# A cross-attention and mixture-of-experts kernel: block 0's values by eight products, the context split in halves, the lo parts of Q and K made by VectorE, and block 14's last group moved into routing

## The chip, the cores and the metric

One core of a Trainium2 chip runs the kernel. The core has five engines with instruction queues of their own: TensorE (PE in the profile; its loads of stationary operands are PEld), VectorE (DVE), ScalarE (ACT), GpSimd (POOL) and SyncE (SP), which here issues most of the transfers. They wait for one another by semaphores. The metric is the device time of one execution in microseconds, as a median of several.

## The reference, cut to what matters

```python
def attn(q, k, v, Wq, bq, Wk, bk, Wv, bv, Wo, bo):     # q: layernorm(x); k, v: ctx
    Q = (q @ Wq.T + bq).reshape(bs, sl, H, HD)         # H = 16, HD = 64
    K = (k @ Wk.T + bk).reshape(bs, sl, H, HD)
    V = (v @ Wv.T + bv).reshape(bs, sl, H, HD)
    weight = softmax(einsum('bshd,bsgd->bshg', Q, K))  # per token, head against head
    return einsum('bshg,bsgd->bshd', weight, V).reshape(bs, sl, nf) @ Wo.T + bo
def ffn(x, w_gate, w_shared_up, w_shared_down, w_up, w_down):
    ...                                                # shared expert, and top 6 of 64 experts
x = x + tanh(g_xattn) * attn(layernorm(x), ctx, ctx, ...)
x = x + tanh(g_ffn) * ffn(layernorm(x), ...)
```

There are 4096 tokens of 1024 values. The attention is inside one token: its 16 heads of Q against its 16 heads of K, and the 16 x 16 weights over its 16 heads of V.

## The kernel before, in words

**Numbers.** An fp32 matrix is split into an fp16 hi part (by ACT, a copy) and an fp16 lo part (what the hi part leaves; weights are multiplied by 64 first). A product is three matmuls, hi by hi, hi by lo and lo by hi, that add up in the same PSUM bank.

**Value phase** (`value_phase`). V = ctx Wv for 16 blocks of 256 tokens, `block_of(i)` being (i + 1) mod 16. Each block is done in Strassen-Winograd form: seven products `A11, S2, A12, S3, S1, A22, S4`, each over four chunks of 128 rows, three matmuls of 512 columns per chunk, so 84 matmuls. The moving sums (S1 to S4, by POOL, `add_up`) are made for each block; the weights of the seven products are made once at the front: `v_stage` holds the rows of Wv as they land, `t_w` their sums and differences (POOL, and DVE's `move_first`, the line with `t_w<-v_stage`), and `split_vw(k, group)` makes the hi parts on ACT and the lo parts on DVE. Group 0 is the first rows' first half, group 1 and 3 are made from `t_w`, group 2 is the second rows, which stand in both halves of the columns. DVE drains the banks (`drain`), `move_u3` and `split_v` on POOL and ACT finish a block's outputs, and SP stores them to HBM (`v_dram`). The chunks of Wq and Wk are split in the same phase (`weights_at`).

**Attention phase** (`attention_phase`). One step per block b, in 16 units n; `project(b, n)` is 24 matmuls of 256 columns, from `ct` (the split context) for n >= 8 and from the normalized x. At even n DVE's `keep` drains a pair of units into `whole`; ACT's `split_qk` makes the hi part of the 128x512 pair and POOL's `split_qk` the lo part (L829), in `qk`'s order, which is strided. The block before is attended meanwhile, in four groups i of 32 x 2 tokens. `due(b, n, lag)` says which group is due in unit n: group i begins at unit 1 + 4i and each link of its chain comes a unit later. The links are `scores` (PE), `extract` (ACT), `mask_scores` (POOL), `maxima` (DVE), `lower` (POOL), `exps` (ACT), `inverses` (DVE), `divide` (POOL), `turn_probs` (DVE, L1037), `split_probs` hi (ACT, L920) and lo (DVE, L1044, four operations), `weigh` (PE, L1141, 24 matmuls with the values that SP loaded from `v_dram`), `keep_attn` (ACT, L932) and `store` (SP). Group 3 of a block thus ends in the next step: its `weigh` stands in unit 2. The context of block b + 1 is loaded at the start of step b and split at the start of step b + 1 (`split_ctx`, ACT and then POOL, 128x2048). x of the next block is normalized and split in units 3 to 12. In the steps 12 to 14 some weights of the later phases are split (`JOBS_OF`); in the last step, 15, the units 8 to 15 split the eight chunks of Wo (`split_wo`, ACT and DVE L1015), and the groups of block 14 are spaced by three units instead of four (`is_last`), so that all of them end within the step.

**Routing phase** (`routing_phase`). 32 tiles of 128 tokens: `project(t, half)` by Wo, the second layernorm, the gate, the shared expert. The groups of block 15 (`LAST`) are attended between the first tiles' products, in an order written out by hand in each engine's `first`, `step_0` and `step_1`. Then follow the 64 experts.

**Order.** Each engine runs its own instruction list in order, written out by hand, and waits for semaphores' counts; no planner is involved. In the units the order of the calls within `step` is the order on that engine. For example, on DVE in a unit:

```python
for a, i in due(b, n, SPLIT):
    split_probs(a, i)
if n % 2 == 0 and n >= 2:
    keep(b, n // 2 - 1)
if not more and 0 <= n - WO_SPLIT < KC:
    split_wo(n - WO_SPLIT)
```

## Time and profile before

| what | us |
|---|---|
| median of 3 runs (lowest, highest) | 3068.11 (3065.52, 3072.16) |
| the profiled execution, its own time | 3070.6 |
| its span | 3068.7 |
| PE busy in the span | 2905.8 (95%) |
| DVE, POOL, ACT busy | 2194.7 (72%), 1838.3 (60%), 1452.5 (47%) |

The time of an execution is 1.9 us longer than the span of its instructions. Times in the rows below are microseconds from the span's start. In the profile the value phase lasts until about 330 us, the attention steps until about 1224 us (the last of them, step 15, from about 1140 us), routing from there on, with the experts behind it. A timeline's row is start, duration, engine, line, operation, output <- inputs, shapes and count; where a row has a count above 1 the duration is that of all of them, and the bracket gives the idle time before it and what ended it.

### The profile page before, as it was taken

The page shows a single profiled execution, that of the slowest core. Times are in us where ns is not written, and L with a number is a line of the kernel's source. Part 1 is how long each engine was busy: PE and PEld are TensorE (multiplying, and loading weights), DVE is VectorE, ACT ScalarE, POOL GpSimd, SP SyncE. Part 2 cuts the span into 40 slices and gives each one's busy share as a digit, 9 for nine tenths or more (in the row PEclk, how much of TensorE's full clock was granted, in tenths as well). Part 3 has the DMA queues.
Part 4 walks back from the last instruction along what each step waited for, and adds up shares of the span by engine and source line. Part 5 has one row for each costly group of instructions (what it writes and reads, how often), then busy time and mean ns, then how long its engine had stood idle before and what let it go on. Part 6 is the DMA issues. An engine that isn't in the chain of part 4 may idle for free.

```text
span 3068.7 us, 77374 instructions
## 1 busy us (share of the span) xinstructions
PE 2905.8 (95%) x29440; PEld 1779.9 (58%) x29440; DVE 2194.7 (72%) x3287; ACT 1452.5 (47%) x2164; POOL 1838.3 (60%) x1600
## 2 busy tenths in 40 slices
PE   6999999999998987899999989999999999999997
PEld 2444777877787775466666556444444444444443
DVE  7876577676767765678888776777767777677774
ACT  4443356566665655311111114555555555555553
POOL 6776544545454453355555564776777767777674
PEclk9999999999999998999999999999999999999999
DMA  4553343433334335344444555899999999999996
GB/s 144 170 167 116 97 101 91 114 90 102 97 97 115 95 88 152 105 135 135 137 137 137 152 139 180 236 253 270 255 245 255 261 255 267 267 256 274 271 277 130
DMA packets 391285, 526.60 MB, mean 172 GB/s; under 512 B 238846, under 2 KB 286974, under 8 KB 382928
## 3 DMA queue, kind: packets, MB, share of 16 engines
q1 hardware_dynamic: 311248, 322.75, 34.5%
q0 software_dynamic: 79872, 201.48, 27.9%
q8 instruction: 125, 2.05, 0.3%
q14 instruction: 40, 0.33, 0.0%
HBM read 356.00 MB, written 201.79 MB: 182 GB/s over the span
## 4 chain that ended last, share of the span: by engine, by line
PE 72%; DVE 9%; issue 7%; POOL 5%; ACT 5%; DMA 2%; POOLq 0%; DVEq 0%; SPq 0%; ACTq 0%
PE eturn_ps L2381 5%; PE g_ps L2392 4%; PE v_ps L2392 4%; PE g_ps L2394 4%; PE g_ps L2393 4%; PE v_ps L2394 3%; PE v_ps L2393 3%; PE edown_ps L2411 3%; PE edown_ps L2410 3%; PE edown_ps L2409 3%; DVE whole L1008 3%; PE v_ps L514 3%; PE v_ps L516 3%; PE v_ps L515 3%; PE proj_ps L1106 3%
## 5 line engine op out<-in xcount | busy, mean ns | idle before, releaser
L2163 POOL DMA_INDIRECT out<-outs,target x252 | 399.8, 1587 | 219.5 <-ACT outs L2260 159.1
L2130 POOL DMA_INDIRECT rows<-rows_dram,index x256 | 387.5, 1514 | 118.2 <-POOL index L2126 59.6
L2282 DVE TENSOR_TENSOR ext_lo<-eturn_ps,ext_hi 128x1024 f16<-128x1024 f32 x254 | 310.6, 1223 | 200.7 <-ACT ext_hi L2217 200.3
L829 POOL TENSOR_TENSOR qk_lo<-whole,qk_hi 128x512 f16<-128x512 f32 x128 | 209.2, 1634 | 350.3 <-ACT qk_hi L901 350.3
L2217 ACT ACTIVATE ext_hi<-eturn_ps 128x1024 f16<-128x1024 f32 x254 | 260.0, 1024 | 145.0 <-PE eturn_ps L2381 144.6
L1106 PE MATMUL proj_ps<-xt,wq_wo_hi 128*128 128x256 f16 x1024 | 287.8, 281 | 9.3 <-DVE whole L1008 6.6
L1107 PE MATMUL proj_ps<-xt,wq_wo_hi 128*128 128x256 f16 x1024 | 287.1, 280 | 0.0
L1108 PE MATMUL proj_ps<-xt,wq_wo_lo 128*128 128x256 f16 x1024 | 287.0, 280 | 0.0
L1106 PE MATMUL proj_ps<-ct,wk_hi 128*128 128x256 f16 x1024 | 280.6, 274 | 0.0
L2260 ACT ACTIVATE outs<-edown_ps,weight 128x512 f32<-128x512 f32 x252 | 173.2, 688 | 226.6 <-PE edown_ps L2411 225.6
L1107 PE MATMUL proj_ps<-ct,wk_hi 128*128 128x256 f16 x1024 | 279.9, 273 | 0.0
L1108 PE MATMUL proj_ps<-ct,wk_lo 128*128 128x256 f16 x1024 | 279.9, 273 | 0.0
L1469 POOL DMA_INDIRECT table_dram<-record,entry x192 | 230.9, 1203 | 75.8 <-issue 49.3
L2354 DVE TENSOR_SCALAR outs<-edown_ps,weight 128x512 f32<-128x512 f32 x252 | 189.1, 751 | 104.4 <-PE edown_ps L2411 104.4
L1008 DVE SCALAR_TENSOR_TENSOR whole<-proj_ps,bias 64x256 f32<-64x256 f32 x512 | 215.9, 422 | 36.7 <-PE proj_ps L1108 28.2
L2277 DVE SCALAR_TENSOR_TENSOR ew_lo<-ew_in,ew_hi 128x2048 f16<-128x2048 f32 (+1 forms) x128 | 223.9, 1749 | 0.4 <-ACT ew_hi L2204 0.4
L1044 DVE TENSOR_TENSOR probs_t<-sc_t,probs_t 32x256 f16<-32x256 f32 x256 | 177.9, 695 | 55.6 <-ACT probs_t L920 52.0
L1865 PE MATMUL o_ps<-wq_wo_hi,at_hi 128*128 128x512 f16 x512 | 196.1, 383 | 13.1 <-DVE wq_wo_lo L1015 8.0
L514 PE MATMUL v_ps<-vw_hi,xo_hi 128*128 128x512 f16 x448 | 173.0, 386 | 29.5 <-DVE vw_lo L421 29.2
L2381 PEld LDWEIGHTS eturn_ps<-squares,rows 64*128 64x128 f16 x8128 | 132.8, 95 | 109.3 <-DVE ext_lo L2282 74.4
L2409 PE MATMUL edown_ps<-ew_hi,h_hi 128*128 128x512 f16 x512 | 194.1, 379 | 2.2 <-DVE h_lo L2295 2.2
L1867 PE MATMUL o_ps<-wq_wo_hi,at_lo 128*128 128x512 f16 x512 | 195.8, 382 | 0.0
(229 smaller groups left out, 7978.8 us busy)
## 6 DMA issues: line engine op xcount, KB each, us to landing
ew_in<-w_up SPq DMA_DIRECT2D x64, 1024.0 KB
ew_in<-w_down SPq DMA_DIRECT2D x64, 512.0 KB
c_in<-ctx_t SPq DMA_DIRECT2D x23, 1024.0 KB, 5.5
v_dram<-vt SPq DMA_DIRECT2D x64, 256.0 KB, 2.3
x_in<-x SPq DMA_DIRECT2D x16, 1024.0 KB, 5.2
values<-v_dram SPq DMA_DIRECT2D x32, 512.0 KB, 5.8
attn_dram<-attn SPq DMA_DIRECT2D x64, 256.0 KB, 2.2
a_in<-attn_dram SPq DMA_DIRECT2D x32, 512.0 KB, 4.4
```

The costliest lines, as they stand in the source:

```text
L514: pe.matmul(out, ch, wh, start=(k == 0), stop=False)
L1008: last = dve.scalar_tensor_tensor(kept(m, half, odd), bank_of_pair(m, half, odd), 1.0 / SCALE, bias[rows, 2 * m:2 * m + 2].unsqueeze(2).br ...
L1106: pe.matmul(out, wh, mine[:, 0, k, :], start=(k == 0), stop=False)
L1107: pe.matmul(out, wh, mine[:, 1, k, :], start=False, stop=False)
L1108: last = pe.matmul(out, wl, mine[:, 0, k, :], start=False, stop=(k == KC - 1))
L2130: pool.indirect_dma_start(out=rows[par][:, k, :], out_offset=None, in_=rows_dram, in_offset=bass.IndirectOffsetOnAxis(ap=index[:, par, k:k ...
L2163: pool.indirect_dma_start(out=out, out_offset=bass.IndirectOffsetOnAxis(ap=target[:, k:k + 1], axis=0), in_=outs_of(e)[:, k, :], in_offset ...
L2217: act.activation(by_half(xt_hi, e, k), turned_ps(e, k).rearrange("p h k t -> p k h t"), ACT.Copy).then_inc(xt_hi_made, 1)
L2282: dve.tensor_tensor(by_half(xt_lo, e, k), turned_ps(e, k).rearrange("p h k t -> p k h t"), by_half(xt_hi, e, k), ALU.subtract).then_inc(xt ...
L2381: last = pe.matmul(turned_ps(e, k)[:, h, c, :], rows[par][half, k, w * D + c * P:w * D + (c + 1) * P], squares[half], start=(w == 0), stop ...
L2392: pe.matmul(out, wh, xt_hi[par][:, c, :], start=(c == 0), stop=False)
L2409: pe.matmul(to, hh, w_hi[:, par, cols], start=True, stop=False)
```

## The change

- Block 0 of the value phase is no longer done by seven products. `plain` does the four outputs directly: for each of eight chunks of rows, four products of three matmuls (96 matmuls), from the rows as they land (`split_row`, both column halves) and the four quarters of the context (`split_plain`). POOL makes no sums for it and starts on `t_w` at once. The combined weights (groups 1 and 3) are made for block 1; on ACT and DVE the order at the front changes accordingly (rows, group 2, differences, group 1, x parts of block 1, group 3). Row 3 of Wv is loaded ahead of the second half of the context. The loads of Wq and Wk wait for block 0's four products.
- `split_ctx(b, part)` splits the context in two halves, in units 0 and 4 (`CTX_AT`), on ACT behind that unit's `split_probs` and on POOL first in the unit. The load of the next block's context, and of the first four chunks of Wo in the last step, is issued in unit 4 instead of ahead of unit 0.
- The lo parts of Q and K (`split_qk`) go from POOL to DVE: in odd units from 3 on, behind `split_probs` and ahead of the next `keep`, and once behind the last `keep`.
- The last step spaces its groups like the others. The tail of group 3 of block 14 (turn, splits, `weigh`, `keep_attn`, `store`) goes into routing's `first` and tile 0; the values of block 15 are loaded in SP's `first`, behind its last weights. The first projection of routing waits for Wo chunk by chunk. `weigh(LAST, 3)` stands behind the second half of tile 2's projection instead of ahead of it, with `shared_down(0)` behind it, and `keep_attn(LAST, 1)` ahead of `score_of` and `split_hidden`.

The diff, cut to its core:

```diff
+CTX_AT = (0, 4)
-        apart = 3 if is_last(b) else 4
-        for i in range(NP):
-            at = 1 + apart * i + lag
-            if (min(at, UNITS - 1) if is_last(b) else at) == n:
-                found.append((b.plus(-1), i))
+        found += [(b.plus(-1), i) for i in range(NP) if 1 + 4 * i + lag == n]
...
         load_v(2)
+        load_v(3)
         load_ctx(0, slice(HALF, KC), c_par_landed[0])
-        load_v(3)
         for k in range(HALF, KC):
             load_v(k)
...
     def gpsimd_program(pool, ahead):
...
-        add_up(0, (S1, S3, S2))
         for k in range(HALF):
             first, second = v_stage[:, k], v_stage[:, k + HALF]
...
-        add_up(0, (S4,))
+        add_up(1, (S1, S3, S2, S4))
...
     def vector_program(dve, ahead):
+        def split_row(k):
+            for n, (to, hi) in enumerate(((vw_lo[:, A11, k, :], vw_hi[:, A11, k, :]),
+                                          (b12[1][:, k, :], b12[0][:, k, :]))):
+                dve.wait_ge(vw_hi_made, 2 * k + n + 1)
+                dve.scalar_tensor_tensor(to, v_stage[:, k, n * 512:(n + 1) * 512], SCALE, hi,
+                                         ALU.mult, ALU.subtract).then_inc(vw_lo_made, 1)
...
+        split_plain(0)
+        split_plain(1)
         for k in range(HALF):
-            split_vw(k, 0)
+            split_row(k)
+        split_plain(2)
+        split_plain(3)
         for k in range(HALF):
+            split_vw(k, 2)
+        for k in range(HALF):
+            move_first(k)
         for k in range(HALF):
             split_vw(k, 1)
-        split_x(0, A12)
-        for k in range(HALF):
-            split_vw(k, 2)
-        after(0, A11)
-        split_x(0, S3)
-        split_x(0, S1)
-        after(0, S2)
+        split_x(1, A11)
+        split_x(1, S2)
+        split_x(1, A12)
+        dve.tensor_tensor(bias_step[:], bias_v[:, 0:512], bias_v[:, 512:D], ALU.subtract).then_inc(step_made, 1)
+        drain_plain(0)
+        drain_plain(1)
         for k in range(HALF):
             split_vw(k, 3)
-        split_x(0, A22)
-        split_x(0, S4)
+        split_x(1, S3)
+        drain_plain(2)
+        split_x(1, S1)
+        drain_plain(3)
+        split_x(1, A22)
+        split_x(1, S4)
         shared["make_mask"](dve)
...
     def tensor_program(pe):
+        def plain():
+            for k in range(KC):
+                first, row = k < HALF, k % HALF
+                for w in range(OUTS):
+                    t, c = w % 2, w // 2
+                    if w == 0 or (w == 2 and first):
+                        pe.wait_ge(vw_lo_made, 2 * k + c + 1 if first else VW_AT[2] + row + 1)
...
+                    pe.matmul(out, ch, wh, start=(k == 0), stop=False)
+                    pe.matmul(out, ch, wl, start=False, stop=False)
+                    last = pe.matmul(out, cl, wh, start=False, stop=(k == KC - 1))
...
+        plain()
+        for i in range(1, NBLK):
             for j in range(SEVEN):
                 product(i, j)
...
     def sync_program(sp, early, job):
-            if more:
-                load_ctx(b.plus(1))
-            else:
-                for m in range(4):
-                    load_wo(m)
             for n in range(UNITS):
+                if n == CTX_AT[1] and more:
+                    load_ctx(b.plus(1))
+                if n == CTX_AT[1] and not more:
+                    for m in range(4):
+                        load_wo(m)
...
     def gpsimd_program(pool, early):
-        def split_ctx(b):
-            pool.wait_ge(ct_hi_made, b.times(1, 1))
-            pool.tensor_tensor(ct[:, 1], c_in[:], ct[:, 0], ALU.subtract).then_inc(ct_made, 1)
+        def split_ctx(b, part):
+            ks = slice(part * KC // 2, (part + 1) * KC // 2)
+            pool.wait_ge(ct_hi_made, b.times(2, part + 1))
+            pool.sem_inc(apart, 1)
+            pool.tensor_tensor(ct[:, 1, ks], c_in[:, ks], ct[:, 0, ks], ALU.subtract).then_inc(ct_made, 1)
...
             for n in range(UNITS):
-                if n % 2 == 1 and n >= 3:
-                    split_qk(b, (n - 3) // 2)
+                if n in CTX_AT and not is_static(b, 0):
+                    split_ctx(b, CTX_AT.index(n))
...
-            split_qk(b, PAIRS - 1)
...
     def scalar_program(act, early, job):
         def step(b, more):
-            if not is_static(b, 0):
-                split_ctx(b)
             for n in range(UNITS):
...
                     split_probs(a, i)
+                if n in CTX_AT and not is_static(b, 0):
+                    split_ctx(b, CTX_AT.index(n))
...
     def vector_program(dve, early, job):
+        def split_qk(b, m):
+            dve.wait_ge(qk_hi_made, b.times(PAIRS, m + 1))
+            dve.tensor_tensor(part_of_qk(1, b, m), whole_pair(m), part_of_qk(0, b, m), ALU.subtract
+                              ).then_inc(qk_lo_made, 1)
...
                     split_probs(a, i)
+                if n % 2 == 1 and n >= 3:
+                    split_qk(b, (n - 3) // 2)
                 if n % 2 == 0 and n >= 2:
                     keep(b, n // 2 - 1)
...
             keep(b, PAIRS - 1)
+            split_qk(b, PAIRS - 1)
...
 def routing_phase(nc, ctx, persistent, attention, wo, x, b_o, w_gate, w_shared_up, w_shared_down, attn_dram, rows_dram,
...
             for m in range(EARLY_JOBS, len(jobs)):
                 load_job(m)
+            for half in range(2):
+                load_values(LAST, half)
...
         def first():
+            split_probs(BEFORE, NP - 1)
             extract(LAST, 0)
+            keep_attn(BEFORE, NP - 1)
             exps(LAST, 0)
...
             gate_hidden(t.plus(-1))
+            keep_attn(LAST, 1)
             score_of(t.plus(-1))
             split_hidden(t.plus(-1))
-            keep_attn(LAST, 1)
...
         def first():
+            turn_probs(BEFORE, NP - 1)
+            split_probs(BEFORE, NP - 1)
             maxima(LAST, 0)
...
+        def wo_chunk_made(c):
+            pe.wait_ge(attended["wo_lo_made"], c + 1)
...
-            pe.wait_ge(attended["wo_lo_made"], KC)
...
             if t.register is None and t.base == 0:
+                weigh(BEFORE, NP - 1)
                 scores(LAST, 0)
...
-                weigh(LAST, 3)
-            if down_it and not is_held(t.plus(-2)):
+            if down_it and not is_held(t.plus(-2)) and not (t.register is None and t.base == 2):
                 shared_down(t.plus(-2))
             project(t, 1, range(KC // 2, KC)).then_inc(o_made, 1)
+            if t.register is None and t.base == 2:
+                weigh(LAST, 3)
+                shared_down(t.plus(-2))
```

## Rows read from the trace of the kernel before

**Rows 1.** Busy time by stage: window, length, busy (count) by engine, granted clock, DMA

```profile
core 0: us, PE busy (x) PEld busy (x) DVE busy (x) ACT busy (x) POOL busy (x), PEclk, DMA share, GB/s
0.00:52.77 52.77, 23.31 (x58) 5.50 (x58) 40.12 (x29) 21.75 (x28) 36.79 (x29) 1.00 0.35 129
52.77:330.50 277.73, 277.73 (x1287) 125.81 (x1287) 213.38 (x275) 113.39 (x185) 192.52 (x141) 1.00 0.45 149
330.50:1139.80 809.30, 747.19 (x8427) 639.35 (x8426) 560.63 (x1075) 470.62 (x886) 394.34 (x363) 0.98 0.40 99
1139.80:1224.20 84.40, 61.08 (x628) 47.86 (x627) 50.26 (x83) 47.34 (x85) 32.59 (x25) 0.86 0.48 144
1224.20:1290.40 66.20, 52.12 (x583) 32.05 (x583) 42.00 (x87) 27.26 (x59) 22.82 (x33) 0.90 0.33 96
1290.40:3069.00 1778.60, 1744.33 (x18470) 929.34 (x18467) 1288.33 (x1739) 772.10 (x922) 1159.22 (x1012) 0.99 0.78 213
```

**Rows 2.** Waits of PE, 340 to 1290 us: total, times, longest

```profile
PE attn_ps L1141 <- DVE probs_t L1044: 62.7, 31, 7.4
```

**Rows 3.** Timeline of DVE, first 62 us: start, duration, operation, count

```profile
5.25 0.69 DVE L417 TENSOR_TENSOR xo_lo<-c_even,xo_hi 128x512 f16<-128x512 f32 x1 [5.25 <-ACT xo_hi L351]
...
14.22 6.76 DVE L472 TENSOR_TENSOR t_w<-v_stage 128x512 f32<-128x512 f32 x4
...
20.90 1.74 DVE L417 TENSOR_TENSOR xo_lo<-v_sums,xo_hi 128x512 f16<-128x512 f32 x1
...
22.57 6.69 DVE L421 SCALAR_TENSOR_TENSOR vw_lo<-t_w,vw_hi 128x1024 f16<-128x1024 f32 x3
...
34.33 7.93 DVE L421 SCALAR_TENSOR_TENSOR vw_lo<-v_stage,vw_hi 128x1024 f16<-128x1024 f32 x4
...
42.19 1.28 DVE L430 SCALAR_TENSOR_TENSOR v_part<-v_ps,bias_v 128x512 f32<-128x512 f32 x2
...
45.19 7.52 DVE L421 SCALAR_TENSOR_TENSOR vw_lo<-t_w,vw_hi 128x1024 f16<-128x1024 f32 x4
```

**Rows 4.** Timeline of ACT, first 40 us

```profile
9.62 0.63 ACT L363 ACTIVATE vw_hi<-v_stage 128x512 f16<-128x512 f32 x1 [0.79 <-DMA v_stage<-w_qkv]
...
12.47 0.63 ACT L363 ACTIVATE vw_hi<-v_stage 128x512 f16<-128x512 f32 x1 [2.22 <-DMA v_stage<-w_qkv]
```

**Rows 5.** Timeline of DVE, a step boundary, and one later step

```profile
703.04 4.54 DVE L1044 TENSOR_TENSOR probs_t<-sc_t,probs_t 32x256 f16<-32x256 f32 x4 [3.84 <-ACT probs_t L920]
...
717.61 1.70 DVE L1044 TENSOR_TENSOR probs_t<-sc_t,probs_t 32x256 f16<-32x256 f32 x4
...
824.99 3.08 DVE L1044 TENSOR_TENSOR probs_t<-sc_t,probs_t 32x256 f16<-32x256 f32 x4
```

**Rows 6.** Timeline of ACT, the same boundary

```profile
698.52 1.11 ACT L901 ACTIVATE qk_hi<-whole 128x512 f16<-128x512 f32 x1 [0.49 <-DVE whole L1008]
...
699.53 1.90 ACT L877 ACTIVATE ct<-c_in 128x2048 f16<-128x2048 f32 x1
```

**Rows 7.** Timeline of POOL, the same boundary

```profile
699.81 1.53 POOL L829 TENSOR_TENSOR qk_lo<-whole,qk_hi 128x512 f16<-128x512 f32 x1 [1.09 <-ACT qk_hi L901]
...
701.51 4.07 POOL L801 TENSOR_TENSOR ct<-c_in,ct 128x2048 f16<-128x2048 f32 x1 [0.17 <-ACT ct L877]
```

**Rows 8.** Busy time in a stretch behind a wait, and in one step

```profile
707.60:711.20 3.60, 3.57 (x38) 2.67 (x39) 3.45 (x9) 1.77 (x3) 0.72 (x2) 0.61 0.80 263
...
696.40:750.00 53.60, 50.80 (x579) 43.20 (x576) 38.38 (x74) 32.39 (x64) 27.07 (x25) 0.97 0.43 99
```

**Rows 9.** Timeline of PE: `weigh` at three places, and the first routing projection

```profile
707.63 0.86 PE L1141 MATMUL attn_ps<-probs_t,values 128*64 128x128 f16 x24 [2.26 <-DVE probs_t L1044]
...
721.53 0.86 PE L1141 MATMUL attn_ps<-probs_t,values 128*64 128x128 f16 x24
...
734.40 0.86 PE L1141 MATMUL attn_ps<-probs_t,values 128*64 128x128 f16 x24 [0.54 <-DVE probs_t L1044]
...
1217.44 0.61 PE L1865 MATMUL o_ps<-wq_wo_hi,at_hi 128*128 128x512 f16 x1 [8.04 <-DVE wq_wo_lo L1015]
...
1270.73 1.49 PE L1141 MATMUL attn_ps<-probs_t,values 128*64 128x128 f16 x24 [8.94 <-ACT attn L932]
```

More of the change, by code:

```diff
@@ L92 @@
 W_SLOTS = 6
-VW_PARTS = 4 * HALF
+VW_PARTS = 5 * HALF
 X_IN, X_STATS, CT_SPLIT = 10, 12, 14
 X_SPLIT = (14, 15)
-def is_last(b):
-    return b.register is None and b.base == NBLK - 1
 def due(b, n, lag):
@@ L126, in jobs_at, with products_before, sums_before, drained_before @@
     return [m for m, at in zip(jobs, JOB_AT) if at == n]
+def products_before(i):
+    return max(SEVEN * i - SEVEN + OUTS, 0)
+def sums_before(i):
+    return max(4 * (i - 1), 0)
+def drained_before(i):
+    return max(9 * i - 9 + OUTS, 0)
 def block_of(i):
@@ L150, in value_phase @@
     bias_step = at(226816, "bias_step", [P, 512], F32)
+    b12 = [at(158368 + part * 4096, f"b12_{part}", [P, HALF, 512], F16) for part in range(2)]
     whole_v = at(217760, "whole_v", [P, 2, 512], F32)
@@ L205, in bank @@
     def bank(i, j):
[L207 removed]
+        return v_ps[j if i == 0 else (SEVEN * (i - 1) + j + OUTS) % 8][:]
     DRAINS = 9
@@ L333, in gpsimd_program @@
                 split_v(i, which)
-                if which == C11:
+                if which == C11 and i >= 1:
                     move_u3(i)
@@ L782, in sync_program @@
         steps(sp, step)
-        for half in range(2):
-            load_values(Step(NBLK - 1), half)
-        return store
+        return load_values, store
     def gpsimd_program(pool, early):
@@ L836, in ahead @@
             if i == CT_SPLIT:
-                split_ctx(Step(0))
+                for part in range(2):
+                    split_ctx(Step(0), part)
         def step(b, more):
@@ L941, in ahead @@
             if (i, j) == (CT_SPLIT, 0):
-                split_ctx(Step(0))
+                for part in range(2):
+                    split_ctx(Step(0), part)
             if i in X_SPLIT and j == 2:
@@ L1427, in step @@
                 clear()
+            if t.register is None and t.base == 1:
+                store_attn(BEFORE, NP - 1)
             if t.register is None and t.base in (1, 2, 3):
@@ L1861, in tensor_program, with three @@
     def tensor_program(pe):
-        def three(to, stationary, moving, chunks, these=None):
+        def three(to, stationary, moving, chunks, these=None, ready=None):
             for c in these or range(chunks):
+                if ready is not None:
+                    ready(c)
                 pe.matmul(to, stationary(0, c), moving(0, c), start=(c == 0), stop=False)
```

195 lines of the change are left out of this document (114 added, 81 removed).

## The prediction

> **What bounds the kernel now.** I read the busy time of each engine by stage first [rows 1], because a saving is worth something only where TensorE (PE) waits. The reader is to see three kinds of stage. In the value phase from 52.77 to 330.50 us PE is busy for all of 277.73 us: 1287 matmuls, so 277.73 / 1287 = 0.2158 us each, and nothing but fewer matmuls or an earlier start helps there. The same holds from 1290.4 on (1744.33 of 1778.60 us), which the change does not touch. In between lie the three places that it does touch: the first 52.77 us, in which PE works 23.31 us; the attention steps, 809.30 us with 747.19 busy; and step 15 with the start of routing, 84.40 + 66.20 us with 61.08 + 52.12 busy, at a mean granted clock of 0.86 and 0.90. So 29.5 + 62.1 + 23.3 + 14.1 = 129 us of PE time are open there.
>
> Then the waits of PE [rows 2]: of the attention's 62.1 us almost all (62.7 us, 31 waits, up to 1290 us) is one kind, `weigh` waiting for VectorE's lo parts of the probabilities. The front of the program [rows 3] shows VectorE (DVE) busy 40.12 of 52.77 us with weight parts that the first block needs, and [rows 4] when the rows of Wv land. Last, one step boundary in detail [rows 5 to 9], and two waits at the end of step 15 [rows 9].
>
> **Part 1, block 0 by eight products.** It adds 96 - 84 = 12 matmuls, 12 x 0.2158 = 2.6 us. In return PE can start on rows as they land, and block 0 needs no sums of POOL. What is late next is block 1, which needs the combined weights that block 0 needed before, from the same DVE queue. I add up that queue. Rows of Wv: ScalarE takes rows 2 and 3 at 9.62 and 12.47 us, with half of the context landing between, so a transfer takes about 1.42 us [rows 4]; with the new order of loads row 4 lands near 13.9, ACT's hi part of 1024 takes about 1.1, and DVE starts on rows 4 to 7 near 15.0. From there [rows 3]: four lo parts 128x1024 of rows 4 to 7, 7.93; four differences t_w, 6.76; four lo parts of group 1, 4 x 6.69 / 3 = 8.92; three lo parts of x and bias_step, which is of the same kind and size, 4 x 1.74 = 6.96; two drains, 1.28; four lo parts of group 3, 7.52; S3's lo part, 0.69. The sum is 40.1, so S3 of block 1 could begin at 55.1 if POOL works beside all of it as in these rows, at 51 if POOL is done before the x parts and the last four (x's lo part is 0.69 alone and 1.74 beside POOL, [rows 3]), and at 56 if row 4 lands later; POOL now begins earlier and ends earlier, so I take 53.8. By then PE has done block 0 and three products of block 1, 96 + 36 = 132 matmuls, if it ran ahead: at the 0.40 us of the front (23.31 / 58, although the granted clock reads 1.00 there, [rows 1]) they would take 53 us and end near 60, at 0.2158 us 28.5 us. PE now has work with hardly a pause from the first row on, and I take it that its pace is up well before 54.
>
> All the value phase's matmuls are then 96 + 15 x 84 = 1356, of which 1224 remain at 53.8: 53.8 + 1224 x 0.2158 = 318.0 against 330.5. **Term A is -12.5 us** (-10 to -15).
>
> **Part 2, the context in halves and the lo parts of Q and K on DVE.** A step takes 53.60 us with PE busy 50.80 at a mean granted clock of 0.97 [rows 8], so at the full clock that work would take 49.3. At the boundary shown, group 3 of the block before waits longest. POOL's ct of 128x2048, 4.07 us [rows 7], runs at the same time as DVE's four lo parts, which take 4.54 us instead of 1.70 [rows 5], and PE waits 2.26 us [rows 9]; the following stretch has a mean granted clock of 0.61 [rows 8], below the higher level of 2.4 GHz, which costs 3.6 x 0.39 = 1.4 us more. A POOL operation of 1.5 us that arrives in the middle makes the four take 3.08 [rows 5].
>
> With halves, ACT's part before the hi parts of the probabilities (1.90 us, [rows 6]) goes behind them, but DVE now has two lo parts of Q and K ahead of the transpose of group 3, so the hi parts start when they did. POOL's first half, 4.07 / 2 = 2.03 us, then arrives in the midst of DVE's four: 1.70 + about 1.85 = 3.55 instead of 4.54, and `weigh` of group 3 comes **1.0 us earlier**, its wait falling to about 1.2, with no dip behind it.
>
> Group 0 pays. DVE's split_qk stands behind keep, and waits for ACT's hi part (1.11 us, [rows 6]) with the statistics of x and then the transpose of group 0 queued behind it, which comes about 0.8 us later (the hi part's 1.1 and the 0.7 of split_qk, less the 1.0 by which group 3 is earlier). Then the second half of the context at n = 4 meets group 0's lo parts, 3.55 instead of 1.70: they end near 717.6 + 0.8 + 3.55 = 721.95 instead of 719.3 [rows 5]. PE came to this `weigh` at 721.53 without a wait; earlier by 1.0 and by the dip's 1.4, it is there near 719.1 and waits about 2.9 us. So the wait of group 3 has gone to group 0, whose `weigh` is 0.4 us later than before; group 1, which waits 0.6 us before [rows 9], then has slack (-0.6); and a dip of 1.4 us follows about half of these waits, as it now does behind those of group 3 (+0.7). Net **+0.5 us a step**, or 54.2.
>
> The price of split_qk on DVE itself is not in the trace. The nearest row on DVE is a lo part 128x512 of fp32, 0.69 us, and 1.74 against POOL's work [rows 3]; but those read in order, and this one reads `whole` and writes with strides. ACT's hi part of the same 512 with the same strides takes 1.11, where its 2048 in order take 1.90 [rows 6]: that is over twice the time for an element. POOL's lo part takes 1.53 [rows 7]. So 0.69 to 1.5; I take 0.7, nearest the row of the same engine, type and size. Eight of them add 5.5 us to a DVE that is busy 38.4 of 53.6 us [rows 8]; what a higher price delays is group 0's chain, in which one or two of them stand.
>
> The Trainium skill, "VectorE: DVE Perf Modes", section on the TRN2 errata, gives an fp32 tensor_tensor as (N + 151) / 0.96 ns, 691 ns for 512, with no term for strides; the row of 0.69 agrees. By that rule a step stays at +0.5 us; by ACT's strided 1.11 it would be 2 x 0.4 more, about +1.3.
>
> Over some 12 steps with this boundary: **term B is +6 us**. Its lower bound: the second half finds DVE already at its fourth part and costs nothing, group 0 is on time, -2 a step, -26 over 13. The upper: each part 1.1 to 1.5 us and a dip in every step, +2, +26. SyncE's load of the context moves from the start to n = 4, ahead of nothing that is due in the step (it is needed at the next step's n = 0, some 40 us later), so it costs nothing.
>
> **Part 3, step 15 and the start of routing.** Before, 84.40 us pass from the end of step 14 to the scores of (15,0) [rows 1]; spacing 3 packs the same chains closer, PE runs at 0.86, and the first projection waits 8.04 us for the last Wo chunk [rows 9], then takes 1224.2 - 1217.44 = 6.7 us. After: spacing 4 makes step 15 like other steps, 53.6 us. DVE still has its 50.26 us of work there [rows 1], plus 5.5 of split_qk, minus about 2.2 of group (14,3), which leaves: 53.5, so it is nearly full, and the last chunk of Wo comes 2 to 5 us after the step's end. The wait chunk by chunk lets PE do seven of eight chunks before. Projection (5.2 to 6.7) and `weigh` (14,3) (0.86, [rows 9], and a wait of 2 to 3) follow: 53.6 + 3 + 6 + 3 + 0.9, plus about 2 for what slow clock is left = 68.6 us. That is **-15.8** (-13 to -21 by these; -5 if DVE decides). Its store and POOL's early work hide behind projections.
>
> Next, `weigh` (15,2) waits 8.94 us for ACT's keep_attn [rows 9]; keep_attn (15,1) now comes ahead of two operations of ACT, 1.3 us earlier, and `weigh` (15,3) is moved behind half a projection, which covers its wait of about 2: -3.7 (-1 to -6). **Term C is -19.5 us.** The loads of block 15's values behind SyncE's last weights are needed 20 us later and cost nothing.
>
> **The sum** is -12.5 + 6 - 19.5 = -26: 3070.6 - 26 = 3044.6 for the profiled execution. Its own time is 2.5 above the median of the three runs, 3068.11, so I predict 3042.
>
> **Rivals.**
> 1. *Slower: DVE becomes the bound of the steps.* split_qk at 1.5 us, with group 0's wait over 3 us and a dip in every step: +3 x 14 = +42, or 3068 - 32 + 42 = 3078. It ends on the slower side and outweighs A and C from +32 / 14 = 2.3 us a step on. For it: ACT's strided row and the missing row on DVE; against: DVE has 15 us free in a step and PE's waits are at two groups only.
> 2. *The steps gain.* The second half costs group 0 nothing and the wait of group 3 is gone: -2 x 13 = -26, or 3068 - 32 - 26 = 3010. For it: half an operation blocks half as long; against: POOL reaches both halves just as DVE begins its four.
> 3. *Block 0 gains nothing*, because DVE's queue or PE's clock at the front decides (60 us instead of 53.8 for S3): A is -6 to 0, 3048 to 3054. For it: DVE is as busy at the front as before.
> 4. *Step 15 stays bound by DVE*: C is -5, 3056.
>
> **Numbers.** My forecast 0.55 (own range 3030 to 3058), rival 1 0.10, rival 2 0.15, rival 3 0.10, rival 4 0.10. The range of 3014 to 3066 leaves out most of rival 1, the far half of rival 2 and a little more. About 0.2%, 6 us, is what a measurement of this kernel tells from no change. Faster: most of the forecast (0.52), rivals 2 (0.15), 3 (0.08) and 4 (0.07), 0.82; the same: 0.09; slower: rival 1 and the tail of B's upper bound, 0.09.
>
> **What would show it.** The value phase's last matmul at 318 instead of 330.5, and S3 of block 1 near 54. Steps of about 54.2 us; the four lo parts of groups 3 and 0 at 3.5 us each with POOL's ct of 2.0 beside them; waits of 1.2 and 3.0 us ahead of their `weigh`; split_qk on DVE at 0.7. Scores of (15,0) 68.6 us after step 14, no wait of 8 us for Wo, and from there to the projection of tile 3 about 62 us instead of 66.2. Wrong would make it above all a split_qk of over 1.1 us, or a wait of group 0 in every step that is longer than the one of group 3 was.

## The result and the profile after

The change makes the kernel slower, by a little: 3074.8 us (median of 19 runs, 3072.67 to 3082.02) against 3069.62 (19 runs, 3065.52 to 3076.44), a ratio of 1.0021, 95% interval 1.0014 to 1.0027. The prediction said 3042, 0.9 per cent faster, and its range ended at 3066. The span of the profiled execution grows from 3068.7 to 3071.6 us.

The stages of the changed kernel, cut at the same marks as [rows 1] (end of the front, last matmul of the value phase, end of step 14, scores of (15,0), projection of tile 3); columns as there:

```profile
core 0: us, PE busy (x) PEld busy (x) DVE busy (x) ACT busy (x) POOL busy (x), PEclk, DMA share, GB/s
0.00:53.30 53.30, 33.23 (x133) 13.80 (x133) 46.69 (x36) 24.69 (x32) 36.39 (x28) 0.90 0.43 158
53.30:320.10 266.80, 266.07 (x1224) 120.02 (x1224) 205.88 (x264) 110.28 (x182) 186.88 (x137) 0.99 0.43 148
320.10:1158.50 838.40, 754.61 (x8425) 644.66 (x8425) 658.72 (x1195) 473.12 (x901) 221.71 (x260) 0.96 0.38 96
1158.50:1231.80 73.30, 56.22 (x627) 45.94 (x624) 57.78 (x93) 46.33 (x82) 17.56 (x16) 0.95 0.43 141
1231.80:1295.80 64.00, 52.17 (x586) 32.30 (x583) 40.59 (x86) 28.75 (x63) 21.18 (x31) 0.90 0.48 124
1295.80:3071.60 1775.80, 1744.77 (x18470) 929.09 (x18467) 1286.91 (x1741) 771.93 (x922) 1164.18 (x1013) 0.99 0.78 214
```

Put beside [rows 1] this is the account of the whole:

| stretch | before | after | difference | predicted |
|---|---|---|---|---|
| to the value phase's last matmul | 330.5 | 320.1 | -10.4 | -12.5 |
| steps 0 to 14 | 809.3 | 838.4 | +29.1 | +6 |
| step 15 to the scores of (15,0) | 84.4 | 73.3 | -11.1 | -15.8 |
| from there to the projection of tile 3 | 66.2 | 64.0 | -2.2 | -3.7 |
| from there to the end of the span | 1778.3 | 1775.8 | -2.5 | 0 |

Two of the three terms are there, some us short. The attention steps lose more than both give. In them PE's busy time grows by 7.4 us at a mean granted clock of 0.96 instead of 0.98, and its idle time from 62.1 to 838.4 - 754.6 = 83.8 us. PE's wait for the lo parts of the probabilities was 47.4 us in the steps 0 to 14 (26 waits) and is now 73.2 us (24 waits), 25.8 us more. The line that answers to [rows 2], from 330 to 1290 us, is longer in total as well, though the wait comes less often (27 times instead of 31):

```profile
PE attn_ps L1227 <- DVE probs_t L1127: 84.6, 27, 8.7
```

A step boundary of the changed kernel shows how, beside [rows 5 to 9]. DVE's timeline (start, duration):

```profile
699.94 1.16 DVE L1093 TENSOR_TENSOR qk_lo<-whole,qk_hi 128x512 f16<-128x512 f32 x1 [0.48 <-ACT qk_hi L978]
...
704.02 1.06 DVE L1093 TENSOR_TENSOR qk_lo<-whole,qk_hi 128x512 f16<-128x512 f32 x1 [1.16 <-ACT qk_hi L978]
...
705.00 0.43 DVE L1120 STREAM_TRANSPOSE sc_t<-sc 128x256 f32<-128x256 f32 x1
...
707.19 3.63 DVE L1127 TENSOR_TENSOR probs_t<-sc_t,probs_t 32x256 f16<-32x256 f32 x4 [1.76 <-ACT probs_t L997]
...
714.79 1.06 DVE L1093 TENSOR_TENSOR qk_lo<-whole,qk_hi 128x512 f16<-128x512 f32 x1 [0.48 <-ACT qk_hi L978]
...
715.76 1.28 DVE L1059 BATCH_NORM_STATS2 stats<-x_in 128x6 f32<-128x512 f32 x2
...
720.76 0.45 DVE L1120 STREAM_TRANSPOSE sc_t<-sc 128x256 f32<-128x256 f32 x1 [1.79 <-POOL sc L905]
...
723.00 3.60 DVE L1127 TENSOR_TENSOR probs_t<-sc_t,probs_t 32x256 f16<-32x256 f32 x4
```

The lo part of Q and K (`qk_lo`) takes 1.06 to 1.16 us on DVE, not 0.7. Two of them stand at the end of the step, the second 1.16 us after a wait for ACT, and group 3's transpose behind them starts at 705.00. It could have started at 700.3, as POOL's divide shows:

```profile
699.64 0.62 POOL L905 TENSOR_TENSOR sc<-sc,rsums 128x256 f32<-128x256 f32 x1 [1.84 <-DVE rsums L1114]
...
708.41 2.12 POOL L884 TENSOR_TENSOR ct<-c_in,ct 128x1024 f16<-128x1024 f32 x1 [8.15 <-ACT ct L954]
...
720.10 0.63 POOL L905 TENSOR_TENSOR sc<-sc,rsums 128x256 f32<-128x256 f32 x1
...
724.19 2.12 POOL L884 TENSOR_TENSOR ct<-c_in,ct 128x1024 f16<-128x1024 f32 x1 [3.46 <-ACT ct L954]
```

At the next group it is the other way round: split_qk at 714.79 pushes the statistics to 715.76, POOL waits for them ahead of group 0's divide, and this comes at 720.10, although its sums were there at 714.3. Then POOL's second half (724.19, 2.12 us) falls into DVE's four lo parts, which take 3.60 us instead of 1.70. PE's `weigh` of the two groups (first two rows), and three waits of the end of step 15, which answer to [rows 9]:

```profile
710.88 0.86 PE L1227 MATMUL attn_ps<-probs_t,values 128*64 128x128 f16 x24 [1.83 <-DVE probs_t L1127]
...
726.65 1.49 PE L1227 MATMUL attn_ps<-probs_t,values 128*64 128x128 f16 x24 [3.44 <-DVE probs_t L1127]
...
1216.41 0.38 PE L1961 MATMUL o_ps<-wq_wo_hi,at_hi 128*128 128x512 f16 x1 [3.88 <-issue]
...
1230.42 1.49 PE L1227 MATMUL attn_ps<-probs_t,values 128*64 128x128 f16 x24 [8.67 <-DVE probs_t L1127]
...
1277.64 1.49 PE L1227 MATMUL attn_ps<-probs_t,values 128*64 128x128 f16 x24 [8.32 <-ACT attn L1009]
```

Ahead of the wait of 8.67 us, DVE makes the lo parts of two tiles for the projections (`at_lo`), the second of them (1219.23 to 1222.60) beside an addition of POOL, and then drains the last pair and does the last split_qk, before group 3 of block 14 can be transposed:

```profile
1215.09 1.22 DVE L1748 TENSOR_TENSOR at_lo<-a_in,at_hi 128x1024 f16<-128x1024 f32 x1
...
1219.23 3.37 DVE L1748 TENSOR_TENSOR at_lo<-a_in,at_hi 128x1024 f16<-128x1024 f32 x1
...
1225.51 1.04 DVE L1093 TENSOR_TENSOR qk_lo<-whole,qk_hi 128x512 f16<-128x512 f32 x1 [1.15 <-ACT qk_hi L978]
1226.47 0.43 DVE L1120 STREAM_TRANSPOSE sc_t<-sc 128x256 f32<-128x256 f32 x1
```

```profile
1218.19 3.33 POOL L1538 TENSOR_TENSOR rx_in<-rx_in,bo_row 128x1024 f32<-128x1024 f32 x1
```

At the boundary, PE waits 1.83 us for group 3 and 3.44 us for group 0. Behind the second wait the clock falls to the lower of its two levels (1.2 GHz) for most of the next 3.4 us, here the granted clock of the stretch as a share of the higher:

```profile
726.60:730.00 3.40, 3.35 (x35) 2.70 (x36) 2.74 (x6) 0.42 (x1) 2.11 (x2) 0.55 0.70 198
```

In steps 0 to 14 the granted clock stands at half for 61.4 us, against 37.5 before. PE's busy time, which holds what the slow clock costs, has 7.4 us of the 29; the other 21.7 us are waiting.

The front did what was forecast. DVE's groups follow one another with hardly a pause, and S3 of block 1 starts at 53.30, forecast 53.8:

```profile
14.32 8.42 DVE L478 SCALAR_TENSOR_TENSOR vw_lo<-v_stage,vw_hi 128x1024 f16<-128x1024 f32 x4 [0.42 <-ACT vw_hi L390]
...
29.36 8.90 DVE L478 SCALAR_TENSOR_TENSOR vw_lo<-t_w,vw_hi 128x1024 f16<-128x1024 f32 x4
...
46.07 6.57 DVE L478 SCALAR_TENSOR_TENSOR vw_lo<-t_w,vw_hi 128x1024 f16<-128x1024 f32 x4
...
52.56 0.68 DVE L474 TENSOR_TENSOR xo_lo<-v_sums,xo_hi 128x512 f16<-128x512 f32 x1
```

```profile
53.30 0.39 PE L573 MATMUL v_ps<-vw_hi,xo_hi 128*128 128x512 f16 x1 [3.61 <-DVE xo_lo L474]
```

### The profile page after: what moved, and what is told of

Same layout as the page of the kernel before. It is cut to its first block, busy times and chain, and to the rows that moved or that the text cites. A ratio compares the mean times of both kernels' runs of the same rounds, so it can differ in the third digit from the quotient of the medians.

```text
span 3071.6 us, 77284 instructions
## 1 busy us (share of the span) xinstructions
PE 2907.1 (95%) x29452; PEld 1785.8 (58%) x29452; DVE 2296.6 (75%) x3411; ACT 1455.1 (47%) x2181; POOL 1647.9 (54%) x1483
## 4 chain that ended last, share of the span: by engine, by line
PE 67%; DVE 9%; ACT 5%; issue 5%; POOL 4%; DMA 1%; DVEq 0%; POOLq 0%; ACTq 0%; SPq 0%
PE eturn_ps L2483 5%; PE v_ps L2494 4%; PE g_ps L2494 4%; PE v_ps L2496 4%; PE g_ps L2496 4%; PE v_ps L2495 4%; PE g_ps L2495 4%; PE proj_ps L1192 4%; PE edown_ps L2513 3%; PE edown_ps L2512 3%; PE edown_ps L2511 3%; PE proj_ps L1193 3%; PE proj_ps L1194 3%; DVE whole L1086 3%; PE o_ps L1961 3%
## 5 line engine op out<-in xcount | busy, mean ns | idle before, releaser
L2494 PE MATMUL v_ps<-ext_hi,ew_hi 128*128 128x512 f16 x512 | 195.4, 382 | 0.0
L2494 PE MATMUL g_ps<-ext_hi,ew_hi 128*128 128x512 f16 x512 | 195.4, 382 | 0.0
L1962 PE MATMUL o_ps<-wq_wo_lo,at_hi 128*128 128x512 f16 x512 | 195.1, 381 | 0.0
```

The lines of the kernel that those rows point to most:

```text
L2494: pe.matmul(out, wh, xt_hi[par][:, c, :], start=(c == 0), stop=False)
```

## The experiments

All ratios are to the kernel before, run on the same chip, with 95% intervals. e1 to e4, e5 to e8 and e9 to e12 ran on three chips, on which the kernel before took 3068.9, 3066.9 and 3071.6 us; between these groups the ratios are the better measure. "Steps" is the time from the value phase's last matmul to that of step 14, from one trace of each kernel; five kernels whose steps do their work as before (before, e4, e8, e9, e12) show 805.7 to 812.8 us, so differences below some 7 us tell nothing. In three of these (e4, e8, e12) the context is loaded in unit 4, as in the changed kernel; so that edit of the steps costs nothing that shows. The steps are worked out from PE's timeline, as is the table of groups further down.

**Both edits of the steps, undone alone and together.**

> The changed kernel with the lo parts of Q and K back on GpSimd; the context stays in halves, the value phase and the end of step 15 stay changed. Theory Q (split_qk on VectorE sets the loss: at 1.10 us instead of 0.7 it stands ahead of group 3's transpose twice, and ahead of the statistics on which GpSimd's divide of group 0 hangs): group 0's hi parts start 1.5 us or more earlier in the step, its wait of 3.7 us falls under 2, the dip of the clock behind it is gone, steps are about 53 us or less instead of 56.3, and the time is 3074.8 - 14 x 2.5 to 3.3, about 3028 to 3040. Theory H (the second half of the context sets it, because it meets group 0's lo parts and stretches them from 1.7 to 3.6 us): those lo parts stay at 3.6, PE still waits 2.5 us or more there with a dip, and the time is 3055 or more.

```diff
 # e1: gpsimd_program, step; split_qk gone from vector_program
+                if n % 2 == 1 and n >= 3:
+                    split_qk(b, (n - 3) // 2)
                 if more:
                     for t in tile_at("stats", n):
```

Measured: 3060.6 us, ratio 0.9968 (0.9956 to 0.9981); steps 824.4 instead of 838.6.

> The changed kernel with the context split whole at the start of a step, as before; split_qk stays on VectorE. Theory H: group 0's lo parts take 1.7 us again instead of 3.6, its wait loses 1.9 us and its dip; about -2 to -3 a step, 3074.8 - 28 to -42, 3033 to 3047. Theory Q: the wait moves back to group 3, whose hi parts are now behind both the two split_qk and ScalarE's whole context, so that it grows from 2.1 to 4 or 5 us; the time stays within 10 us of 3075, or gets longer.

```diff
 # e2: scalar_program and gpsimd_program, step
+            if not is_static(b, 0):
+                split_ctx(b)
             for n in range(UNITS):
-                if n in CTX_AT and not is_static(b, 0):
-                    split_ctx(b, CTX_AT.index(n))
```

Measured: 3058.3 us, 0.9963 (0.9953 to 0.9973); steps 818.2.

> The changed kernel with one edit: in a unit VectorE does split_qk after the statistics, norms and lo parts of x, instead of ahead of keep and of them. Theory Q, that the place in the queue is what costs: the statistics begin 1.5 us earlier, so GpSimd's divide and group 0's hi parts do too, the wait of 3.7 us falls to about 2.2 and most of its dips are gone: -1.5 to -2.5 a step, 3040 to 3054. If it is the price of 1.10 us alone, or theory H, the time stays within 5 us of 3075.

```diff
 # e3: vector_program, step
-                if n % 2 == 1 and n >= 3:
-                    split_qk(b, (n - 3) // 2)
                 if n % 2 == 0 and n >= 2:
                     keep(b, n // 2 - 1)
...
                         split_x(b.plus(1), t)
+                if n % 2 == 1 and n >= 3:
+                    split_qk(b, (n - 3) // 2)
```

Measured: 3061.0 us, 0.9972 (0.9962 to 0.9982); steps 823.0.

> The changed kernel with both edits of the steps undone (context whole at the start, lo parts of Q and K on GpSimd), so that only the value phase and the end of step 15 with the start of routing stay changed. All theories: the steps go back to 53.7 us, and the time is that of before less what the trace shows of the two other parts, 10.4 and 11 to 15 us: 3069.6 - 21 to -26, 3044 to 3048. If the steps' edits are not what costs, it stays near 3075.

(e4 is e1 and e2 together.) Measured: 3058.2 us, 0.9963 (0.9952 to 0.9975); steps 812.8.

Only the time of e1 falls where a theory, H, had it, and there PE waits 1.9 us for group 0, less than the 2.5 that H asked for. Each edit undone alone brings 14 to 20 us of the steps back, both together 25.8, so neither Q nor H holds by itself, and the cost of one depends on the other. The table of groups below shows how: in e1 group 0's lo parts still take 3.6 us, but PE's waits there (1.9 us) and at group 1 (2.8 us) are shorter than the one of 3.9; in e2 they take 1.7 us again and the wait stands at group 3 (2.7 us). Only with both edits does group 0 wait 3.9 us. And the run with both undone should have been 10 us faster than it was; that is taken up below.

**The place of the second half, and the engine of split_qk.**

> The changed kernel with one edit: the second half of the context is split by ScalarE in unit 2 and by GpSimd at the head of unit 3, where GpSimd is idle for some 5 us, instead of in unit 4 on top of group 0's lo parts; split_qk stays on VectorE in its place. Theory I (the two costs meet in one chain: split_qk on VectorE starts group 0's hi parts 1.7 us later, the second half stretches its lo parts by 1.9, and PE's wait passes 3.5 us with a dip of the clock behind it in every step): the lo parts take 1.7 us again, the wait falls from 3.9 to about 2, half of the dips or more are gone, steps of about 54 instead of 56.4 us, and the step part is 12 to 14 times 2 to 2.5 us shorter: 3040 to 3050. Rival (the halves cost by their place behind split_probs on ScalarE, or by the load at n = 4, not by the overlap): within 6 us of 3075.

```diff
 # e5
+CTX_HI_AT = (0, 2)    # scalar_program
+CTX_LO_AT = (0, 3)    # gpsimd_program, first in the unit
-                if n in CTX_AT and not is_static(b, 0):
-                    split_ctx(b, CTX_AT.index(n))
+                if n in CTX_LO_AT and not is_static(b, 0):
+                    split_ctx(b, CTX_LO_AT.index(n))
```

Measured: 3051.7 us, 0.9940 (0.9924 to 0.9957); steps 811.9. Theory I is borne out in its mechanism: group 0's lo parts take 1.71 us and its wait shrinks to about 1.8 us on average. The time is a little above the range given, and the time at half clock in the steps falls from 61.4 to 41.0 us, by a third where the theory had half or more.

> The same move of the second half, with the lo parts of Q and K on GpSimd (so the earlier run with GpSimd's lo parts, 3060.6, plus the move). Theory I: group 0's wait of 1.9 us there is gone, group 1's wait of 2.8 us stays (its lo parts take 3.4 us, since GpSimd's own lo part of Q and K runs beside them) and keeps its dip: about 1.5 us a step less, 3036 to 3048. Rival (the halves cost nothing once split_qk is on GpSimd): 3058 to 3063.

(e6 is e1 and e5 together.) Measured: 3020.9 us, 0.9841 (0.9824 to 0.9857); steps 785.8. This is far more than either theory had, and the fastest kernel of all: 1.6 per cent faster than before. Its timelines of DVE and of POOL at the boundary that answers to the one above:

```profile
625.19 0.45 DVE L1125 STREAM_TRANSPOSE sc_t<-sc 128x256 f32<-128x256 f32 x1 [0.33 <-POOL sc L907]
...
627.61 3.64 DVE L1132 TENSOR_TENSOR probs_t<-sc_t,probs_t 32x256 f16<-32x256 f32 x4 [1.98 <-ACT probs_t L1007]
...
636.67 1.27 DVE L1069 BATCH_NORM_STATS2 stats<-x_in 128x6 f32<-128x512 f32 x2
...
641.78 0.45 DVE L1125 STREAM_TRANSPOSE sc_t<-sc 128x256 f32<-128x256 f32 x1 [1.79 <-POOL sc L907]
...
644.06 1.70 DVE L1132 TENSOR_TENSOR probs_t<-sc_t,probs_t 32x256 f16<-32x256 f32 x4
```

```profile
624.45 0.61 POOL L907 TENSOR_TENSOR sc<-sc,rsums 128x256 f32<-128x256 f32 x1
...
626.18 1.52 POOL L914 TENSOR_TENSOR qk_lo<-whole,qk_hi 128x512 f16<-128x512 f32 x1 [1.11 <-ACT qk_hi L988]
...
635.06 2.14 POOL L886 TENSOR_TENSOR ct<-c_in,ct 128x1024 f16<-128x1024 f32 x1
...
641.12 0.63 POOL L907 TENSOR_TENSOR sc<-sc,rsums 128x256 f32<-128x256 f32 x1
```

The transpose of group 3 follows POOL's divide within 0.2 us. The statistics start as soon as the sums are done, and group 0's divide follows them. The second half of the context (635.06) runs while DVE has no operation with two operands in SBUF, the memory that DVE and POOL work in (its drains read one of the two from PSUM). The first half still stretches group 3's lo parts to 3.64 us, but PE doesn't wait for them (0.2 in the table below). The time at half clock in the steps falls from 61.4 us in the changed kernel to 17.1, and PE's wait for the lo parts over the steps from 73.2 us to this:

```profile
PE attn_ps L1229 <- DVE probs_t L1132: 32.5, 20, 5.2
```

> The kernel of the run before this one, with one of the eight lo parts of Q and K of a step, the one of unit 9 in which group 1's lo parts of the probabilities stand, made by VectorE behind those. If overlap of a two-operand operation of VectorE with one of GpSimd is what makes each of these waits, group 1's lo parts fall from 3.4 to 1.7 us, no wait over 1.5 us is left but the loop's, and steps take 50.5 to 52 us: 3074.8 - 29 - 14 x 2 to 3, about 3005 to 3020. If a chain of waits on VectorE sets the pace (split_qk waiting for ScalarE), it stays at 3036 to 3048.

```diff
 # e7: e6, and
+QK_ON_DVE = (3,)
+                if n % 2 == 1 and (n - 3) // 2 in QK_ON_DVE:
+                    split_qk(b, (n - 3) // 2)         # vector_program, behind split_probs
...
+            if m - 1 in QK_ON_DVE:                   # gpsimd_program, split_qk
+                pool.wait_ge(qk_lo_made, b.times(PAIRS, m))
...
+            dve.wait_ge(qk_lo_made, b.times(PAIRS, m))   # vector_program, split_qk
```

Measured: 3021.5 us, 0.9854 (0.9835 to 0.9873); steps 785.1, so no gain, and a time just above the shorter range. Group 1's lo parts do fall to 1.70 us and its wait is gone, but group 0 then waits 1.8 us instead of 1.35, and the step is as long. The edit has a second part, by which VectorE and GpSimd wait for each other's lo parts so that these stay in order; what that costs was not measured.

> The changed kernel with split_qk still on VectorE but behind the statistics, and the second half of the context moved to units 2 and 3: the place of both edits mended, the engine kept. If the place in the queue is the whole cost of split_qk on VectorE, the steps come near those of the kernel with GpSimd's lo parts (785.8 us from the value phase to the end of step 14, against 811.9 with the move alone), so about 3022 to 3030. If the cost is that VectorE has eight times 1.1 us more and its chain waits for ScalarE at the end of each step (two of them ahead of group 3's transpose), it stays at 3042 to 3052.

(e11 is e3 and e5 together.) Measured: 3040.9 us, 0.9895 (0.988 to 0.991); steps 806.9. That lies between the two ranges, nearer to the longer one. Better places bring 11 us against e5 in the time (14 by the ratios) and 5 in the steps, which is within the scatter; 21 of the 26 us of steps between e5 and e6 stay with the engine.

The mean over nine steps (attending blocks 2 to 10), in us: when `weigh` of a group starts after the last matmul of the step before, and in brackets the pause of PE ahead of it, start to start (0.2 is none):

| kernel | group 3 | group 0 | group 1 | group 2 | steps |
|---|---|---|---|---|---|
| before | 11.5 (1.6) | 25.0 (0.9) | 38.3 (1.3) | 50.6 (0.2) | 809.3 |
| after | 11.0 (1.3) | 27.1 (3.9) | 41.0 (0.2) | 53.2 (0.2) | 838.6 |
| e1: GpSimd, halves at 0 and 4 | 10.0 (0.2) | 24.0 (1.9) | 38.9 (2.8) | 52.2 (0.2) | 824.4 |
| e2: VectorE, whole | 13.1 (2.7) | 27.0 (0.6) | 39.3 (0.2) | 51.5 (0.2) | 818.2 |
| e5: VectorE, second half moved | 11.7 (1.8) | 25.9 (1.8) | 38.9 (0.3) | 51.2 (0.2) | 811.9 |
| e11: VectorE late, second half moved | 11.5 (1.4) | 25.7 (2.1) | 38.5 (0.2) | 50.8 (0.2) | 806.9 |
| e6: GpSimd, second half moved | 10.0 (0.2) | 23.4 (1.4) | 36.9 (1.4) | 49.2 (0.2) | 785.8 |

**The two other parts alone, and a loss at the start of the experts.**

> The kernel before with only the end of step 15 and the start of routing changed (spacing of four, group 3 of block 14 in routing, Wo chunk by chunk, the moved operations); value phase and steps as before. From the traces: 150.7 us from the end of step 14 to the projection of tile 3 become about 138, so 3069.6 - 12 = 3057 if nothing is given back later; the value phase's 10.4 us are then the rest of what the run with both edits of the steps undone (3058.2) should have and does not show. If the gain is given back at the start of the experts, where that run lost 12 us, the time is 3065 to 3070.

(e8 is the kernel before with the edits of `due`, `load_ctx`, `load_wo`, `routing_phase` and the first projection's waits.) Measured: 3055.4 us, 0.9962 (0.9948 to 0.9976): the 12 us arrive.

> The kernel before with only the value phase changed (block 0 by eight products). If the 10.4 us by which its last matmul comes earlier in the changed kernel reach the end, the time is before less 9 to 12, about 3057. If they are lost behind it, in the steps or at the start of the experts, as the equal times of the run with both edits of the steps undone and the run with the end alone suggest, it is within 4 us of before.

(e9 is the kernel before with the new `value_phase`.) Measured: 3072.5 us, 1.0004 (0.9995 to 1.0013): nothing arrives. Its trace has the projection of tile 3 at 1281.1 instead of 1290.4, and then a longer way to the end, 1769.5 instead of 1758.6 us to the last matmul.

> The fastest kernel so far (lo parts of Q and K on GpSimd, second half of the context in units 2 and 3, 3020.9) with the value phase of before. If the value phase's gain is real there, 3029 to 3033; if not, 3019 to 3024.

(e10 is e6 with the old `value_phase`.) Measured: 3032.8 us, 0.987 (0.9855 to 0.9885): here the value phase is worth 9 to 12 us.

What is lost in e4 and e9 is lost in one place. When routing ends, POOL gathers the rows of the first expert, and in these two the first of the gathers starts only after a pause of 3.49 us (e4; 3.85 in e9) and takes 6.24 us (4.90 in e9), and PE waits for it; POOL's and PE's timelines of e4:

```profile
1835.45 0.19 POOL L2223 CAST index<-table 128x4 int32<-128x4 f32 x1 [4.95 <-issue]
1839.12 6.24 POOL L2227 DMA_INDIRECT rows<-rows_dram,index  x1 [3.49 <-issue]
```

```profile
1848.82 1.03 PE L2478 MATMUL eturn_ps<-squares,rows 64*128 64x64 f16 x32 [4.53 <-DMA rows<-rows_dram,index]
...
1852.98 1.03 PE L2478 MATMUL edown_ps<-squares,rows 64*128 64x64 f16 x32 [3.12 <-DMA rows<-rows_dram,index]
```

In the pause between POOL's two rows stands a transfer of 8 KB of instructions in the queue that otherwise is almost empty (queue, packets, MB, share; e4, 1835.5 to 1839.1 us):

```profile
q14 instruction: 1, 0.01, 0.5%
```

> The kernel with both edits of the steps undone, and 40 empty semaphore instructions more in GpSimd's list at the front, where it idles. Nothing but the place of all its later instructions in memory is different. If the 10 us that that kernel loses at the start of the experts hang on this place (a fetch of instructions, of which one stands beside the first gather in its trace), the time falls from 3058 to about 3048; if on the traffic or on chance, it stays at 3056 to 3060.

```diff
 # e12: e4, make_consts
         pool.memset(power[:], -0.5).then_inc(consts_made, 1)
+        for _ in range(40):
+            pool.sem_inc(apart, 1)
```

Measured: 3046.9 us, 0.9926 (0.9912 to 0.9939), which is 11 us less than without the 40 idle instructions. The same stretch of POOL in e12:

```profile
1829.82 0.19 POOL L2225 CAST index<-table 128x4 int32<-128x4 f32 x1 [4.32 <-DMA table<-table_dram]
1830.96 1.07 POOL L2229 DMA_INDIRECT rows<-rows_dram,index  x1 [0.95 <-POOL index L2225]
1832.34 1.00 POOL L2229 DMA_INDIRECT rows<-rows_dram,index  x1 [0.31 <-issue]
1833.64 5.46 POOL L2229 DMA_INDIRECT rows<-rows_dram,index  x1 [0.30 <-issue]
```

The first gather now follows its index by 1.1 us, the long one is the third, which PE doesn't wait for (as in the kernel before and after), and the way from tile 3's projection to the last matmul is 1761.4 us instead of 1770.6. So the traces put 9.2 of the 11 us there. In e4's pause POOL's queue stands still for 3.1 us between two register moves (1835.75 and 1838.90) that are 0.6 us apart in e12, and the fetch lies between them.

The same place bears on e2 and e3. In their traces the second gather is the long one, PE waits 4.3 and 4.6 us for it, and the way to the last matmul is 7 and 10 us longer than in the changed kernel. These two executions took 5 and 7 us more than the median of their kernels, so the medians need not hold all of it; but for what the steps cost, the steps of e2 and e3 are the better measure than their times.

## Why the prediction was wrong

**The step that failed is part 2, its term B: +6 us forecast, with an upper bound of +26, and +29 measured.** Rival 1, split_qk on VectorE at a higher price with a dip in every step, came nearest and was given 0.10. Of the two signs that the prediction named for being wrong above all, one is there, a wait of group 0 in every step that is longer than group 3's was (3.9 us on average against 1.6); the other, a split_qk of over 1.1 us, is there in part (1.06 us in the median). Point by point:

- *The price of split_qk on DVE.* "I take 0.7, nearest the row of the same engine, type and size." It is 1.06 to 1.16 us. The nearest row was the one with the same strides on another engine, ACT's 1.11 [rows 6]. The Trainium skill, "VectorE: DVE Perf Modes", section on the TRN2 errata, gives 691 ns for this size; the trace of the changed kernel disagrees for this strided operation, and the measurement decides.
- *What stands behind it.* The working had group 0's hi parts 0.8 us later and its `weigh` 0.4 us later than before. Measured are 1.7 and 2.1 us. I counted the price once; it acts twice. At the step's end two split_qk and ScalarE's hi part of the last pair hold the transpose of group 3, which comes 2.7 us later than before; its hi parts were to start when they did and start 0.6 us later, and its `weigh` was to come 1.0 us earlier and comes 0.5 earlier. And split_qk ahead of the statistics delays a divide that POOL holds behind them. e3, e5 and e11 show that the place accounts for a part; with the second half moved e6 against e5 puts VectorE's share at 26 us, with the halves at 0 and 4 e1 against the changed kernel at 14, with the context whole e4 against e2 at 5, within the scatter.
- *The second half.* That it would stretch group 0's lo parts from 1.70 to 3.55 was right (3.60), and that the wait moves from group 3 to group 0 too. e5 takes it away, and 27 us of steps with it.
- *The clock.* I had a dip behind half of the waits of group 0; in the trace 13 of the 14 in the steps have one. The time at half clock grew by 24 us in the steps.
- *How much of PE's idle time is this wait.* I set the 62.7 us of [rows 2] against the 62.1 us that PE is idle in the steps, but they are counted up to 1290 us. In the steps themselves the wait was 47.4 us.
- *What part 2 could have brought.* Rival 2 gave -26 us for the case that the second half costs group 0 nothing. It is what e6 measures in the steps, 785.8 against 809.3 to 812.8, but with split_qk on GpSimd.
- *Part 1* was right in mechanism and nearly in size: -10.4 instead of -12.5. PE's wait of 3.61 us ahead of S3 was followed by 3.4 us at half clock, which the sum didn't have. PE did not work with hardly a pause, as I took it: it stood for 8.96 us ahead of block 1's first product; that cost nothing, since S3 waited for DVE anyway.
- *Part 3* was right in sign and too large: -13.3 instead of -19.5. After the projection PE waits 8.67 us for the lo parts of (14,3), where I had 2 to 3. Most of it is DVE's work ahead of their transpose, two lo parts of tiles of 1.22 and 3.37 us above all, which I left out. The last split_qk is the smaller part: in e6 and e8, where GpSimd makes it, PE still waits 7.1 us there. And `weigh` (15,2) still waits 8.32 us for ACT, which comes to the keep_attn of (15,1) only at 1275.96, behind group 3's hi parts and the gate of the tile.
- *Nothing later changes*, I took it. In the changed kernel that holds; in e4 and e9 it didn't, by 10 us, for a reason that has nothing to do with the stages changed.

Settled by runs: that the two edits of the steps cost 26 us together (e4), how much of it by which place (e5, e11) and engine (e6), and that in e4 the place of POOL's instructions decides some 9 to 11 us at the start of the experts (e12). For e9 the same is argued from the same pause in its trace; it was not run with padding. Not settled: why one of the first three POOL gathers takes 4.9 to 6.5 us in every kernel, and why e7's shorter group 1 doesn't shorten the step.

## What to carry to other kernels

Price a moved operation by the row with its own access pattern, even from another engine, and then list what stands behind it in the new queue and what waits for that on a third engine: here the price was 0.4 us higher, two chains behind it came 1.7 and 2.7 us later, and with a half of the context that fell into one of them 29 us came of a forecast 6. When work of GpSimd is cut in pieces, put the pieces where VectorE has no operation with two operands in SBUF; with split_qk on GpSimd the same two halves cost 12 us of steps in one place (e1 against e4) and gained 27 in another (e6 against e4). And when a gain is seen in a stage but not in the time, compare the later stages too before doubting the stage.

## What the runs showed of the hardware

- Four lo parts of 32x256 on DVE take 1.70 us; one POOL subtraction of 2.12 us that starts among them makes it 3.60 to 3.63. At group 3 the fourth of them, begun beside POOL's (708.41 to 710.54), lasts from 708.47 to 710.82 and so ends 0.3 us after it. The Trainium skill, "SBUF — State Buffer", section on the two separate sides, says that an operation of VectorE with two operands in that memory and one of GpSimd that reads it lock each other out for their whole length; the trace agrees.
- Forty instructions that do nothing, put into GpSimd's list 1.8 ms earlier, shortened the time by 11 us. That a fetch of instructions held POOL there is argued from the traces: it stands in the pause ahead of the first gather in e4, and neither fetch nor pause is there in e12. The Trainium skill, "Runtime: NRT & Kernel Launch", section on instruction fetch mechanics, calls the cost of crossing a block of instructions mostly hidden, and names a taken branch as a case where it isn't. The trace of e4 has no branch of POOL between 1676 and 1978 us, so this is not that case; and if the fetch is what held POOL, it was not hidden: the pause is 3.49 us instead of 0.95, and the time 11 us longer.
- A time measured for a variant can so hold some 10 us that belong to none of its edits; e9 by itself would have been read as "the value phase brings nothing".
